# First attention: transposes in threes, three PSUM banks for them and two for the projections

## The chip, the cores and the metric

The kernel runs on one core of a Trainium2 chip. The time is the time of one execution on the device in microseconds (us). The kernel before took 1621.16 us in the median of three runs (1620.36 to 1624.23).

## The reference

The program computes two transformer blocks. The change touches only the first attention, whose part of the reference reads, in short:

```
nq = rms(x @ w_cq);  q = [nq @ w_dq_nope, rope(nq @ w_dq_rope)]            # 16 heads, 32 + 64 wide
ckv = rms(x @ w_ckv); k1 = [ckv @ w_dk_nope, rope(x @ w_krope)/16]; v1 = ckv @ w_dv
sel = the 32 rows of x with the highest x @ w_imp;  ks, vs = sel @ w_selk, sel @ w_selv   (rope on ks)
kw = x @ w_wink (rope);  vw = x @ w_winv
out = g0*attn(q,k1,v1,causal) + g1*attn(q,ks,vs) + g2*attn(q,kw,vw,causal)  # g = softmax of a gate per batch
x = x + layernorm(out @ w_proj)
```

x is 16 batches of 256 rows of 128 numbers, all in f32. The feed-forward layer, the second attention and the mixture of experts that follow are not changed.

## The kernel before, in words

`phase_attend0` handles one batch in each **turn**: a "first" turn that only projects batch 0, a "second" turn (attends batch 0 and projects batch 1), 14 "body" turns (attend b, project b + 1), a "last" turn (attends batch 15) and a short "drain". Batch b's output projection and normalisation (`y`, `add_y`) are done inside the turn that follows it.

A turn has 24 **slots**. In each slot each engine goes through the same list of things in program order; nothing is scheduled at run time, and the order is that in which `body` of each engine writes them. An engine is strictly in order: a wait on a semaphore holds back all that stands behind it on that engine.

Slot s starts with attention **unit** s (a row tile of 32 queries of 4 heads; kinds "hi" with one tile and "lo" with two smaller ones):

- TensorE: `scores(s)` into one of two banks of `psS`, as column groups (four matmuls, each writing 32 partitions and using 32 columns of the array). The keys are `kk`, whose place 0 holds the keys shared by all heads (`k1`).
- VectorE: mask and maximum (L1012), then 1/sum of the unit before (L1019).
- ScalarE: the exponentials (L1128), which wait for the maximum.
- GpSimd: the division by the sum (L867).
- TensorE: `transposes(u)` of the probabilities into a bank of `psT` (two banks). They come in even slots, two units at a time, those of lag 4 and lag 3. ScalarE and VectorE copy them to `pT` (L748, L750), odd units on ScalarE, even units on VectorE.
- TensorE: `values(k)` in slots 14, 17, 22 and 4 of the next turn.

Between them stand the **tasks** of the table `PLAN`: slot number to names. `krot`, `kn`, `qrot`, `qn`, `v_` are projections of 512 columns in all each, `tok` the latent projections, `s2_`, `s2t_`, `p2_` the attention over selected keys, `trq` and `trk` transposes of the normalised latents and of the shared keys. A task writes one bank of `psM`, which has three: `bank(n)` is its number in the order of tasks modulo 3, and before it TensorE waits until the bank is emptied (`bank_emptied`: the copy of the task three places earlier). `qn`, `kn`, `v_`, `s2_`, `p2_` and `trq` are emptied by ScalarE behind that slot's exponentials (`trq` ahead of them), `qrot`, `krot`, `s2t_`, `tok`, `trk` and `y` by VectorE. In odd slots projections are written as column groups (`groups`), in even slots as whole matmuls 128 columns wide (`mm`).

`trk` stands in slot 22; VectorE copies it to place 0 of `kk` (L940) in slot 23, after it has seen the last scores of the batch, since these still read that place. `add_y` on VectorE (L967 to L984) stands in slot 16.

Of the kernel before, what the change touches and what calls it, by code (L numbers as in the profile page):

```python
# [131 lines left out]
def phase_front(nc, sem, io, g):  # L132
# [399 lines left out]
class Turn:  # L532
# [9 lines left out]
    P2_EXP, P2_PROBS = (5, 11), (7, 13)  # L542
# [38 lines left out]
    def bank(self, n):  # L581
        return (self.starts + self.order[n]) % 3
# [50 lines left out]
def phase_attend0(nc, sem, io, g):  # L633
    resid, ident = g["resid"], g["ident"]
    w_q, w_val = g["w_q"], g["w_val"]
    with ExitStack() as stack:
# [8 lines left out]
        sq = ph.sb("sq", [128, 2, QL])  # L645
# [10 lines left out]
        nq = ph.sb("nq", [128, 2, QL])  # L656
        k1tok = ph.sb("k1tok", [128, 2, 128])
# [111 lines left out]
        with nc.Block() as block:  # L769
# [67 lines left out]
            def _(pool):  # L837
# [6 lines left out]
                def body(t):  # L844
                    for s in range(SLOTS):
                        if t.mode == "first" and s == 6:
# [3 lines left out]
                            nc.gpsimd.memset(kk[D0:128, 1:17, :], 0.0).then_inc(kk_zero, 1)  # L850
# [52 lines left out]
            def _(dve):  # L903
# [3 lines left out]
                def task(n, t):  # L907
# [94 lines left out]
                def body(t):  # L1002
# [39 lines left out]
            def _(act):  # L1042
# [67 lines left out]
                def body(t):  # L1110
                    if t.mode == "second":
                        act.wait_ge(selected_stored, SELECTED_DMAS)
                    for s in range(SLOTS):
                        if "trq" in t.tasks(s):
                            task("trq", t)
# [26 lines left out]
                        if s % 2 == 0 and t.stage(s, LAG):  # L1142
                            u, of = t.stage(s, LAG)
                            act.wait_ge(pT_full, of.unit(u))
                            act.wait_ge(o_full, pT_unused(u, of))
                            evacuate(nc.scalar.copy, u).then_inc(evac_odd, 1)
# [10 lines left out]
            def _(pe):  # L1157
# [11 lines left out]
                def task(n, t, wide):  # L1169
# [1569 lines left out]
```

## Time and profile before

| | before |
|---|---|
| median of three runs | 1621.16 us |
| the profiled execution: its time, its span | 1627.4 us, 1625.6 us |
| busy: TensorE, VectorE, ScalarE, GpSimd | 93%, 72%, 62%, 46% |
| first attention: its first projection starts, its last output projection starts | 61.05 us, 1033.85 us |
| mean granted TensorE clock of the execution | 0.963 |

Line numbers such as L1162 are lines of the kernel before. L1162 is the helper `mm`, through which scores, projections and values go; the tile tells which of them it is (`at_psS` scores, `at_psM` tasks, `at_psO` values). The tile form 128*32 is a column group, 128*128 the whole array. The profile counts each f32 matmul of a program line twice (two passes), and a transpose once. A matmul's busy time reaches into its successor's, since they are pipelined: how long one kind of work holds TensorE is read from the start of one row to the start of the next. Busy times are of one execution, and so are all times in the rows.

### The profile page before, as it was taken

The numbers are of one execution on the slowest core, as the hardware profiler recorded it, in microseconds if no ns is written. First come the engines' busy times: TensorE is split into PE (matmuls) and PEld (weight loads), VectorE is DVE, ScalarE is ACT, GpSimd is POOL, SyncE is SP. The second block draws the span as 40 slices with busy tenths as digits, with TensorE's granted clock in tenths as the row PEclk, the third lists the DMA queues.
The fourth block names the chain that finished last, engine by engine and source line by source line (L and its number), as shares of the span: only waits on it lengthen the run. The fifth ranks groups of instructions, "written<-read, shape, count | busy, mean of one in ns | idle before, by whom it ended". The sixth has DMA issues, their size and how long they took to land. (4 is left out here: it accounts for less than half of the span.)

```text
span 1625.6 us, 46173 instructions
## 1 busy us (share of the span) xinstructions
PE 1515.6 (93%) x16268; PEld 988.7 (61%) x16268; DVE 1167.3 (72%) x5053; ACT 1015.1 (62%) x3690; POOL 753.4 (46%) x949
## 2 busy tenths in 40 slices
PE   6799999999999999999999999785799997899997
PEld 4356666666666666666666666554577775566664
DVE  6477777787787787787787787636478775566666
ACT  2277787777777777778778778423677773233331
POOL 3555556555555555555555554204466773100001
PEclk9799999999999999999999999868699999999998
DMA  5442233223223223223223224463000000000000
GB/s 177 130 98 71 55 73 74 58 69 76 61 70 75 61 67 75 63 69 74 62 70 76 60 68 126 162 245 97 1 3 2 2 2 1 7 7 7 14 7 14
DMA packets 77911, 102.89 MB, mean 63 GB/s; under 512 B 27082, under 2 KB 35827, under 8 KB 77171
## 3 DMA queue, kind: packets, MB, share of 16 engines
q1 hardware_dynamic: 77298, 99.42, 22.5%
q8 instruction: 131, 2.15, 0.6%
q14 instruction: 98, 0.79, 0.2%
q10 hardware_dynamic: 384, 0.52, 0.1%
HBM read 34.34 MB, written 6.82 MB: 25 GB/s over the span
## 5 line engine op out<-in xcount | busy, mean ns | idle before, releaser
L1128 ACT ACTIVATE at_p<-at_p,at_nm 128x256 f32<-128x256 f32 (+7 forms) x1024 | 414.6, 409 | 165.6 <-DVE at_nm L1012 162.8
L867 POOL TENSOR_TENSOR at_p<-at_p,at_rz 128x512 f32<-128x512 f32 (+4 forms) x384 | 331.5, 864 | 305.8 <-DVE at_rz L1019 305.7
L1012 DVE CUSTOM_DVE_ANT_0 at_p<-at_psS,at_e_mask 128x256 f32<-128x256 f32 (+7 forms) x1024 | 262.2, 303 | 108.5 <-PE at_psS L1162 107.7
L1162 PE MATMUL at_psS<-at_kk,at_qT 128*32 128x512 f32 (+7 forms) x4096 | 316.0, 409 | 11.2 <-DVE at_kk L940 10.5
L887 POOL TENSOR_TENSOR main_spare<-at_rc,at_rsn 128x512 f32<-128x512 f32 x128 | 163.8, 1280 | 91.5 <-DVE at_rsn L932 91.4
L1261 PEld LDWEIGHTS at_psT<-main_ident,at_p 128*128 128x128 f32 x1536 | 176.4, 140 | 44.6 <-issue 32.9
L1261 PE MATMUL at_psT<-main_ident,at_p 128*128 128x128 f32 x1536 | 200.8, 273 | 1.8 <-POOL at_p L867 1.6
L1128 ACT ACTIVATION_READ_ACCUMULATOR at_p<-at_p,at_nm 128x1 f32 x1024 | 195.8, 191 | 0.0
L2383 ACT ACTIVATE moe_s<-moe_ps,moe_e_b 128x512 f32<-128x512 f32 x80 | 55.0, 687 | 165.4 <-PE moe_ps L2543 165.4
L1162 PEld LDWEIGHTS at_psS<-at_kk,at_qT 128*32 128x32 f32 x4096 | 105.5, 109 | 85.4 <-issue 48.7
L2543 PE MATMUL moe_ps<-main_xT_all,moe_e_w 128*128 128x512 f32 x320 | 152.2, 607 | 0.0
L1162 PE MATMUL at_psM<-at_nqT,l_w_q 96*32 96x256 f32 (+1 forms) x1292 | 138.6, 392 | 0.9 <-ACT at_nqT L1066 0.6
L2017 POOL TENSOR_TENSOR at_p<-at_p,at_rz 128x512 f32<-128x512 f32 (+3 forms) x128 | 89.4, 724 | 65.6 <-DVE at_rz L2105 65.6
L1162 PEld LDWEIGHTS at_psM<-at_nqT,l_w_q 96*32 96x32 f32 (+1 forms) x1292 | 77.7, 128 | 66.4 <-issue 43.5
L2137 ACT ACTIVATE at_p<-at_psS,at_nm 128x32 f32<-128x32 f32 (+7 forms) x256 | 94.5, 387 | 30.4 <-DVE at_nm L2078 29.9
L1162 PE MATMUL at_psM<-main_xT_all,at_e_w_k 128*32 128x256 f32 (+1 forms) x768 | 105.2, 394 | 6.0 <-POOL at_k1tok L841 5.3
L1162 PE MATMUL at_psO<-l_pT,l_val 128*32 128x256 f32 (+1 forms) x2048 | 95.0, 326 | 0.0
L2543 PEld LDWEIGHTS moe_psY<-moe_e_w,moe_hT 128*128 128x128 f32 x512 | 67.1, 195 | 37.5 <-issue 23.0
L748 DVE COPY l_pT<-at_psT 128x512 f32<-128x512 f32 x128 | 87.0, 680 | 1.9 <-PE at_psT L1261 1.2
L1162 PEld LDWEIGHTS at_psM<-main_xT_all,at_e_w_k 128*32 128x32 f32 (+1 forms) x768 | 60.7, 139 | 43.3 <-issue 27.3
L2543 PEld LDWEIGHTS moe_ps<-main_xT_all,moe_e_w 128*128 128x128 f32 x320 | 57.0, 195 | 48.8 <-issue 45.2
L1012 DVE DVE_READ_ACCUMULATOR2_ANT at_nm<- 128x1 f32 x1024 | 84.8, 83 | 0.0
(337 smaller groups left out, 2840.1 us busy)
## 6 DMA issues: line engine op xcount, KB each, us to landing
at_qT<-main_spare SPq DMA_DIRECT2D x504, 64.0 KB, 2.0
at_kk<-main_spare SPq DMA_DIRECT2D x384, 64.0 KB, 2.0
ffn_w<-w SPq DMA_DIRECT2D x10, 1024.0 KB, 12.5
main_spare<-w SPq DMA_DIRECT2D x6, 1024.0 KB, 7.2
ks_dram<-l_pT SPq DMA_DIRECT2D x12, 256.0 KB, 4.1
at_ksb<-ks_dram SPq DMA_DIRECT2D x16, 192.0 KB, 2.7
main_resid<-x SPq DMA_DIRECT2D x8, 256.0 KB, 5.5
main_at_qk<-w_bias SPq DMA_DIRECT2D x1, 2048.0 KB, 13.5
```

Of the source, the lines that this page charges most:

```text
L748: return copy(pT[:, k % 2, 1024:3072].rearrange("p (b x) -> p b x", b=2)[:, :, at - 1024:at - 1024 + 256], bank.rearrange("p (b x) -> p b ...
L867: nc.gpsimd.tensor_tensor(pv, pv, rz[:, r, 0:n_].unsqueeze(2).to_broadcast([128, n_, w]), ALU.mult).then_inc(norm_ready, 1)
L887: nc.gpsimd.tensor_tensor(dst, rc[:, turn % 2, :].rearrange("p (a t) -> p a t", a=2), rsn[:, turn % 2, :].rearrange("p (a t) -> p a t", a= ...
L1012: nc.vector.tensor_tensor_reduce(p[:, s % P_RING, of_p], psS[:, s % 2, of_bank], mask[:, 256 - w:256], -1.0, FLT_MAX, ALU.add, ALU.min, nm ...
L1128: last = nc.scalar.activation(seg, seg, ACT.Exp, bias=nm[:, r, i:i + 1], scale=-1.0, accum_out=z[:, r, i:i + 1])
L1162: return nc.tensor.matmul(out, lhsT, rhs, start=start, stop=stop, skip_group_check=True)
L1261: last = nc.tensor.transpose(psT[:, u % 2, 128 * i:128 * i + 128], p[:, r, block:block + 128], ident[:])
L2017: last = nc.gpsimd.tensor_tensor(pv, pv, rz[:, r, i::2].unsqueeze(2).to_broadcast([128, 2, at.stop - at.start]), ALU.mult)
L2137: last = nc.scalar.activation(p[:, r, h, to], psS[:, 2 * (s % 2) + h, at], ACT.Exp, bias=nm[:, r, 2 * h + i:2 * h + i + 1], accum_out=z[:, ...
L2383: nc.scalar.activation(s1[:, n % 2, :], ps1[:, n % 2, :], ACT.Silu, bias=b1[:, n:n + 1]).then_inc(s_silu, 1)
L2543: return nc.tensor.matmul(out, lhsT, rhs, start=start, stop=stop, skip_group_check=True)
```

## The change

`psT` gets three banks and `psM` two. Transposes stand in every third slot (s % 3 == 2), three units at a time, of lags 5, 4 and 3; the copies of them follow in the same slots on VectorE (even units) and ScalarE (odd units). Every projection is written as column groups, in even slots too. The shared keys have two places in `kk`, used in turn by batch number, `trk` moves to slot 20, and its copy waits for the last scores of the batch before. `PLAN`, `P2_EXP` and `P2_PROBS` move: `s2t_0` 4 to 5, `trq` 6 to 8, `v_10` 11 to 10, `s2t_1` and `p2_01` 10 to 11, `p2_23` 18 to 17. ScalarE's copy of `trq` is no longer taken ahead of the exponentials. `sq` shares `nq`'s memory.

```diff
@@ PLAN @@
-    1: ["s2_01"], 2: ["krot_0"], 3: ["tok"], 4: ["s2t_0"], 6: ["trq", "krot_1"], 7: ["s2_23"], 8: ["kn_01", "v_00"],
-    10: ["s2t_1", "p2_01"], 11: ["v_10"], 12: ["y", "v_01"], 13: ["v_11"], 14: ["qrot_0"], 15: ["qn_0", "qrot_1"],
-    16: ["qn_1"], 17: ["kn_23", "krot_2"], 18: ["p2_23", "qrot_2"], 19: ["qn_2"], 20: ["krot_3"], 21: ["qn_3"],
-    22: ["qrot_3", "trk"],
+    1: ["s2_01"], 2: ["krot_0"], 3: ["tok"], 5: ["s2t_0"], 6: ["krot_1"], 7: ["s2_23"], 8: ["kn_01", "v_00", "trq"], 10: ["v_10"],
+    11: ["s2t_1", "p2_01"], 12: ["y", "v_01"], 13: ["v_11"], 14: ["qrot_0"], 15: ["qn_0", "qrot_1"], 16: ["qn_1"],
+    17: ["kn_23", "krot_2", "p2_23"], 18: ["qrot_2"], 19: ["qn_2"], 20: ["krot_3", "trk"], 21: ["qn_3"], 22: ["qrot_3"],
@@ class Turn @@
-    P2_EXP, P2_PROBS = (5, 11), (7, 13)
+    P2_EXP, P2_PROBS = (6, 12), (8, 14)
@@ bank @@
-        return (self.starts + self.order[n]) % 3
+        return (self.starts + self.order[n]) % 2
@@ last_in_bank @@
-        at = self.order[n] - 3
+        at = self.order[n] - 2
@@ phase_attend0 @@
-        kk = ph.sb("kk", [128, 1 + 16, T])
-        k1 = kk[:, 0, :]
+        kk = ph.sb("kk", [128, 2 + 16, T])
-        psT = ph.ps("psT", [128, 2, 512])
+        psT = ph.ps("psT", [128, 3, 512])
-        psM = ph.ps("psM", [128, 3, 512])
+        psM = ph.ps("psM", [128, 2, 512])
@@ VectorE @@
-                        if t.attends:
-                            dve.wait_ge(scores_full, t.unit(UNITS - 1))
-                        nc.vector.tensor_scalar(k1, bank[:, 0:T], g["kv_scale"][:], None, ALU.mult).then_inc(k1_ready, 1)
+                        if t.follows:
+                            dve.wait_ge(scores_full, t.unit(-1))
+                        nc.vector.tensor_scalar(kk[:, t.pb % 2, :], bank[:, 0:T], g["kv_scale"][:], None, ALU.mult).then_inc(k1_ready, 1)
-                        if s % 2 == 0 and t.stage(s, LAG + 1):
-                            u, of = t.stage(s, LAG + 1)
-                            dve.wait_ge(pT_full, of.unit(u))
-                            dve.wait_ge(o_full, pT_unused(u, of))
-                            evacuate(nc.vector.tensor_copy, u).then_inc(evac_even, 1)
+                        for lag in (LAG + 2, LAG + 1, LAG):
+                            if s % 3 == 2 and t.stage(s, lag):
+                                u, of = t.stage(s, lag)
+                                if u % 2 == 0:
+                                    dve.wait_ge(pT_full, of.unit(u))
+                                    dve.wait_ge(o_full, pT_unused(u, of))
+                                    evacuate(nc.vector.tensor_copy, u).then_inc(evac_even, 1)
@@ ScalarE @@
-                        if "trq" in t.tasks(s):
-                            task("trq", t)
                         for n in t.tasks(s):
-                            if n != "trq":
-                                task(n, t)
+                            task(n, t)
@@ TensorE: scores, transposes, body @@
-                            head = 1 + 4 * j + k
-                            last = mm(bank[32 * j:32 * j + 32, 0:2 * keys_of(i)], qT[:, j, k, 32 * i:32 * i + 32], kk[:, 0:head + 1:head, 0:keys_of(i)])
+                            head, shared = 2 + 4 * j + k, t.b % 2
+                            last = mm(bank[32 * j:32 * j + 32, 0:2 * keys_of(i)], qT[:, j, k, 32 * i:32 * i + 32], kk[:, shared:head + 1:head - shared, 0:keys_of(i)])
-                    pe.wait_ge(evac_even if u % 2 == 0 else evac_odd, t.b * (UNITS // 2) + u // 2)
+                    emptied_unit = UNITS * t.b + u - 3
+                    if emptied_unit >= 0:
+                        pe.wait_ge(evac_even if emptied_unit % 2 == 0 else evac_odd, emptied_unit // 2 + 1)
-                            task(n, t, mm if s % 2 == 0 else groups)
-                        if s % 2 == 0:
-                            for lag in (LAG + 1, LAG):
+                            task(n, t)
+                        if s % 3 == 2:
+                            for lag in (LAG + 2, LAG + 1, LAG):
                                 if t.stage(s, lag):
                                     transposes(*t.stage(s, lag))
```

The order of TensorE's instructions before, in slots 18 to 20 (scores of units 18, 19 and 20, `p2_23`, `qrot_2`, `qn_2`, `krot_3` and the transposes):

```order
L1162 MATMUL at_psS<-at_kk,at_qT 32x512 x4
L1223 MATMUL at_psM<-main_ident,at_p 128x128 x4
L1162 MATMUL at_psM<-at_nqT,l_w_q 128x256 x2
L1261 MATMUL at_psT<-main_ident,at_p 128x128 x8
L1162 MATMUL at_psS<-at_kk,at_qT 32x320 x4
L1162 MATMUL at_psM<-at_nqT,l_w_q 32x256 x8
L1162 MATMUL at_psS<-at_kk,at_qT 32x192 x4
L1162 MATMUL at_psS<-at_kk,at_qT 32x256 x4
L1162 MATMUL at_psM<-main_xT_all,at_e_w_k 128x256 x2
L1261 MATMUL at_psT<-main_ident,at_p 128x128 x8
```

The same slots after the change:

```order
L1159 MATMUL at_psS<-at_kk,at_qT 32x512 x4
L1159 MATMUL at_psM<-at_nqT,l_w_q 32x256 x8
L1159 MATMUL at_psS<-at_kk,at_qT 32x320 x4
L1159 MATMUL at_psM<-at_nqT,l_w_q 32x256 x8
L1159 MATMUL at_psS<-at_kk,at_qT 32x192 x4
L1159 MATMUL at_psS<-at_kk,at_qT 32x256 x4
L1159 MATMUL at_psM<-main_xT_all,at_e_w_k 32x256 x8
L1183 MATMUL at_psM<-main_ident,at_k1tok 128x128 x2
L1260 MATMUL at_psT<-main_ident,at_p 128x128 x12
```

Slot 18 has lost its transposes and `p2_23`, slot 20 has twelve transposes instead of eight and `trk` ahead of them. The array changes from column groups to its whole width once in these slots where it did so twice.

VectorE in slots 16 and 17 of a body turn before (maxima of unit 16, 1/sum, `add_y` in four rows, a copy of transposed probabilities, maxima of unit 17):

```order
L1012 ISA at_nm 128x1
L1019 RECIPROCAL at_rz<-at_z 128x2
L967 TENSOR_SCALAR at_yn<-main_y,main_y_mv,at_yrstd 128x128 x2
L972 TENSOR_TENSOR main_resid<-main_resid,at_yn 128x256
L980 BN_STATS at_row_stats<-main_resid 128x6 x2
L984 BN_AGGR main_row_mv<-at_row_stats 128x2 x2
L748 COPY l_pT<-at_psT 128x2x256
L1012 ISA at_p,at_nm<-at_psS,at_e_mask 128x32
```

The same place after:

```order
L1008 ISA at_nm 128x1
L1015 RECIPROCAL at_rz<-at_z 128x2
L965 TENSOR_SCALAR at_yn<-main_y,main_y_mv,at_yrstd 128x128 x2
L970 TENSOR_TENSOR main_resid<-main_resid,at_yn 128x256
L978 BN_STATS at_row_stats<-main_resid 128x6 x2
L982 BN_AGGR main_row_mv<-at_row_stats 128x2 x2
L1008 ISA at_p,at_nm<-at_psS,at_e_mask 128x32
```

The copy of slot 16 is gone; two such copies now stand behind `krot_2` in slot 17. `add_y` has kept its place ahead of the maxima of unit 17.

TensorE in slot 17 after the change (scores of unit 17, `kn_23`, `krot_2`, `p2_23`, transposes, the start of `values`):

```order
L1159 MATMUL at_psS<-at_kk,at_qT 32x64 x4
L1159 MATMUL at_psS<-at_kk,at_qT 32x128 x4
L1159 MATMUL at_psM<-main_xT_all,at_e_w_k 32x256 x16
L1220 MATMUL at_psM<-main_ident,at_p 128x128 x4
L1260 MATMUL at_psT<-main_ident,at_p 128x128 x12
L1159 MATMUL at_psO<-at_p2T,at_vsd 32x256 x4
```

Before, the sixteen matmuls of `kn_23` and `krot_2` were followed at once by those into `at_psO`.

## Rows read from the trace of the kernel before

**Rows 1.** Windows: one whole turn; us, busy time and instructions by engine, clock.

```profile
442.50:502.29 59.79, 59.07 (x745) 37.31 (x745) 47.28 (x222) 45.53 (x176) 33.69 (x38) 1.00 0.28 68
```

**Rows 2.** Timeline, TensorE: slots 19 to 21; start us, us, operation.

```profile
430.77 0.75 PE L1162 MATMUL at_psS<-at_kk,at_qT 128*32 128x320 f32 x8
431.33 1.05 PE L1162 MATMUL at_psM<-at_nqT,l_w_q 96*32 96x256 f32 x16
432.19 0.94 PE L1162 MATMUL at_psS<-at_kk,at_qT 128*32 128x192 f32 x16
433.07 1.13 PE L1162 MATMUL at_psM<-main_xT_all,at_e_w_k 128*128 128x256 f32 x4
434.03 1.04 PE L1261 MATMUL at_psT<-main_ident,at_p 128*128 128x128 f32 x8
435.00 0.85 PE L1162 MATMUL at_psS<-at_kk,at_qT 128*32 128x384 f32 x8
435.67 1.05 PE L1162 MATMUL at_psM<-at_nqT,l_w_q 96*32 96x256 f32 x16
436.54 0.94 PE L1162 MATMUL at_psS<-at_kk,at_qT 128*32 128x448 f32 x8
```

**Rows 3.** Timeline, TensorE: slot 23 and slot 0 of the next turn.

```profile
441.31 0.51 PE L1162 MATMUL at_psS<-at_kk,at_qT 128*32 128x64 f32 x16
442.50 1.06 PE L1162 MATMUL at_psS<-at_kk,at_qT 128*32 128x512 f32 x8 [0.68 <-DVE at_kk L940]
```

**Rows 4.** Timeline, TensorE: slots 16, 17 and the start of 18.

```profile
420.85 0.94 PE L1162 MATMUL at_psS<-at_kk,at_qT 128*32 128x448 f32 x8
...
423.65 0.54 PE L1162 MATMUL at_psS<-at_kk,at_qT 128*32 128x64 f32 x16
424.01 1.91 PE L1162 MATMUL at_psM<-main_xT_all,at_e_w_k 128*32 128x256 f32 x32
425.73 0.61 PE L1162 MATMUL at_psO<-at_p2T,at_vsd 128*32 128x256 f32 x8
...
427.46 1.04 PE L1162 MATMUL at_psS<-at_kk,at_qT 128*32 128x512 f32 x8
```

**Rows 5.** Timeline, VectorE: slots 16 and 17.

```profile
422.37 0.38 DVE L1012 CUSTOM_DVE_ANT_0 at_p<-at_psS,at_e_mask 128x224 f32<-128x224 f32 x1
...
423.06 1.61 DVE L967 TENSOR_SCALAR at_yn<-main_y,main_y_mv,at_yrstd 128x128 f32<-128x128 f32 x2
...
425.85 0.66 DVE L748 COPY l_pT<-at_psT 128x512 f32<-128x512 f32 x1
426.43 0.18 DVE L1012 CUSTOM_DVE_ANT_0 at_p<-at_psS,at_e_mask 128x32 f32<-128x32 f32 x1
```

**Rows 6.** Timeline, ScalarE: slots 16 and 17.

```profile
422.79 0.48 ACT L1128 ACTIVATE at_p<-at_p,at_nm 128x224 f32<-128x224 f32 x1 [1.56 <-DVE at_nm L1012]
...
423.74 0.58 ACT L1072 ACTIVATE main_spare<-at_psM 128x512 f32<-128x512 f32 x1
...
427.94 0.56 ACT L1079 COPY main_spare<-at_psM 128x512 f32<-128x512 f32 x1
```

**Rows 7.** Timeline, VectorE: slots 4, 8 and 20.

```profile
392.00 0.67 DVE L944 TENSOR_REDUCE at_m<-at_psM 128x16 f32<-128x512 f32 x1
...
393.31 0.68 DVE L748 COPY l_pT<-at_psT 128x512 f32<-128x512 f32 x1
...
401.84 0.25 DVE L1012 CUSTOM_DVE_ANT_0 at_p<-at_psS,at_e_mask 128x96 f32<-128x96 f32 x1
...
433.20 0.26 DVE L1012 CUSTOM_DVE_ANT_0 at_p<-at_psS,at_e_mask 128x96 f32<-128x96 f32 x1 [0.69 <-PE at_psS L1162]
```

**Rows 8.** Timeline, ScalarE: slot 8.

```profile
403.64 0.56 ACT L1079 COPY main_spare<-at_psM 128x512 f32<-128x512 f32 x1
404.11 0.68 ACT L1089 ACTIVATE l_val<-at_psM,at_rv 128x512 f32<-128x512 f32 x1
```

**Rows 9.** Windows: the first turn; columns as in rows 1.

```profile
61.00:88.00 27.00, 22.17 (x148) 11.67 (x149) 12.24 (x30) 6.11 (x22) 15.48 (x18) 0.75 0.66 185
```

More of the change, by code:

```diff
@@ L744, in evacuate @@
             k, i = u // 6, TILES[u % 6][0]
-            bank = psT[:, u % 2, :]
+            bank = psT[:, u % 3, :]
             if KIND[u % 6] == "hi":
@@ L1006, in body @@
                     for s in range(SLOTS):
-                        if t.projects and s == SLOTS - 1:
-                            task("trk", t)
                         if t.attends and s < UNITS:
@@ L1022, in body @@
                         for n in t.tasks(s):
-                            if n not in ("tok", "trk"):
+                            if n != "tok":
                                 task(n, t)
@@ L1141, in body @@
                             nc.scalar.activation(p2[:, i, :], p2[:, i, :], ACT.Exp).then_inc(e2_ready, 1)
[L1142 to L1146, printed above, removed]
+                        for lag in (LAG + 2, LAG + 1, LAG):
+                            if s % 3 == 2 and t.stage(s, lag):
+                                u, of = t.stage(s, lag)
+                                if u % 2 == 1:
+                                    act.wait_ge(pT_full, of.unit(u))
+                                    act.wait_ge(o_full, pT_unused(u, of))
+                                    evacuate(nc.scalar.copy, u).then_inc(evac_odd, 1)
                         if t.values_group(s):
@@ L1167, in groups, with task @@
                     return last
-                def task(n, t, wide):
+                def task(n, t):
                     bank = psM[:, t.bank(n), :]
@@ L1176, in task @@
                         for i in range(2):
-                            last = wide(bank[:, 192 * i:192 * i + 192], xT[:, 128 * i:128 * i + 128], w_tok[:])
+                            last = groups(bank[:, 192 * i:192 * i + 192], xT[:, 128 * i:128 * i + 128], w_tok[:])
                     if n == "trq":
@@ L1189, in task @@
                         for half in range(2):
-                            last = wide(bank[:, T * half:T * half + T], w_q[:, 1 + half, int(n[-1]), :], nqT[:])
+                            last = groups(bank[:, T * half:T * half + T], w_q[:, 1 + half, int(n[-1]), :], nqT[:])
                     if n[:2] == "qn":
                         for i, part in enumerate((0, 3)):
-                            last = wide(bank[:, T * i:T * i + T], w_q[:, part, int(n[-1]), :], nqT[:])
+                            last = groups(bank[:, T * i:T * i + T], w_q[:, part, int(n[-1]), :], nqT[:])
                     if n[:4] == "krot":
                         for half in range(2):
-                            last = wide(bank[:, T * half:T * half + T], w_k[:, 1 + half, int(n[-1]), :], xT)
+                            last = groups(bank[:, T * half:T * half + T], w_k[:, 1 + half, int(n[-1]), :], xT)
                     if n[:2] == "kn":
                         for i in range(2):
-                            last = wide(bank[:, T * i:T * i + T], w_k[:, 0, int(n[-2]) + i, :], xT)
+                            last = groups(bank[:, T * i:T * i + T], w_k[:, 0, int(n[-2]) + i, :], xT)
                     if n[:2] == "v_":
                         a, i = int(n[2]), int(n[3])
-                        last = wide(bank, xTv[:, 128 * i:128 * i + 128], w_val[:, a, :])
+                        last = groups(bank, xTv[:, 128 * i:128 * i + 128], w_val[:, a, :])
                     if n in ("s2_01", "s2_23"):
@@ L1228, in task @@
                             for k in range(4):
-                                last = wide(bank[:, C * i:C * i + C], oT[:, k, 128 * i:128 * i + 128], w_out[:, k, :], k == 0, k == 3)
+                                last = groups(bank[:, C * i:C * i + C], oT[:, k, 128 * i:128 * i + 128], w_out[:, k, :], k == 0, k == 3)
                     last.then_inc(misc_full, 1)
@@ L1288, in body @@
                         for n in t.tasks(s):
-                            task(n, t, mm if s % 2 == 0 else groups)
-                        if s % 2 == 0:
-                            for lag in (LAG + 1, LAG):
+                            task(n, t)
+                        if s % 3 == 2:
+                            for lag in (LAG + 2, LAG + 1, LAG):
                                 if t.stage(s, lag):
```

12 lines of the change are left out of this document (6 added, 6 removed).

## The prediction

> **What bounds the kernel now.** I read the page's shares first, then the busy time of one turn, then TensorE's timeline from start to start, and last the timelines of VectorE and ScalarE at the places where the change makes TensorE wait for them.
>
> One body turn takes 59.79 us, from scores(0) to scores(0) of the next, at full clock, and TensorE is busy for 59.07 of it; VectorE has 47.28, ScalarE 45.53, GpSimd 33.69 [rows 1]. The reader is to see that the next row of TensorE nearly always begins where the last one's work is done, so what one block takes is the distance of two starts. By this reading scores of 320, 384 columns take 0.56 and 0.67, a grouped pair of 256 columns 0.86 to 0.87, and eight transposes 0.97 [rows 2]; the small "lo" scores (64 and 128 columns) 0.36 [rows 4]. TensorE is the bound, and a microsecond of waiting or work on it in a turn is a microsecond of the span, fourteen times in body turns.
>
> **What the change gives back.** (1) *Fewer changes of the array's shape.* Transposes need the whole width, scores are column groups. Scores grow by 0.11 per 64 columns, so 448 columns should take 0.78; where a wide matmul follows they take 0.88 (432.19 to 433.07), 0.10 more. The wide pair that follows a group takes 0.96 against 0.87 for the same pair in groups, 0.09 more. On the way back, scores of 384 columns pay nothing. The last transposes before them I take 0.1 too long as well, since eight take 0.97 and nothing else stands between them and the scores [rows 2]. That is about 0.3 us per round trip. Twelve per turn become eight (slots 2, 5, ..., 23): 4 x 0.3 = 1.2 us. Its ends are 0.2 and 0.35 a trip, 0.8 to 1.4 us a turn.
>
> The Trainium skill says the same of the direction: "TensorEngine Tiling (Array Packing)", Key Properties, has it that changing the tiling mode, not just the tile, drains TensorE. The trace agrees, at some 0.3 us for there and back.
>
> (2) *The wait for the shared keys.* scores(0) of the next turn starts 1.19 us after the last scores, which take 0.36 [rows 3, 4]. The 0.83 us between are the wait for VectorE's copy of k1. With two places and `trk` two slots earlier this copy is done some ten us ahead. Next in line would be VectorE's maxima of unit 22, which come earlier too. So 0.83 us per turn, which makes 2.03 with (1).
>
> (3) *Grouped projections in even slots* cost nothing: 0.87 in groups, 0.96 or 0.87 wide. `y` alone is unusual, 64 small matmuls of 128 columns. The "lo" scores issue sixteen in 0.36, 23 ns each [rows 4], so 64 would need 1.4, below its column time of 1.7 (eight times 128 columns at 0.11 per 64 gives 1.76). The values issue 40 in 1.73 (425.73 to 427.46), 43 ns each, which would make 2.8 us. I take the near one, nothing; the far end is +1.0 a turn.
>
> **What it adds: waits for a bank.** With two banks a task waits until the copy of the task two places ahead is done; with three it was three places. Mostly that is a slot or more and free. In three places it is not.
>
> *Slot 17*, order `kn_23`, `krot_2`, `p2_23`: `p2_23` waits for ScalarE's copy of `kn_23`, in its own slot. I count from the end of `qrot_1`, at 420.85 before [rows 4]. From there to the maxima of unit 16 1.52 (VectorE still turns `qrot_1`); from these to the maxima of unit 17 the maxima, 1/sum and `add_y`, 425.85 - 422.37 = 3.48, without the copy that stood there [rows 5]; from these to the start of the copy of `kn_23` 427.94 - 426.43 = 1.51, and 0.56 for it [rows 5, 6]: 7.07 us. TensorE meanwhile has scores(16) 0.77, `qn_1` 0.87, scores(17) 0.36, `kn_23` and `krot_2` 1.72 (424.01 to 425.73): 3.72. It waits 3.35 us, some 0.6 of them already at `krot_2`, for the copy of `qn_1` (422.37 + 1.95 [rows 5, 6]). Before, the same copy was as late, but `values` (1.73) and scores(18) lay ahead of `p2_23`, which waited for `qn_1` instead. Behind `p2_23` on TensorE stand twelve transposes, `values(1)` and all further scores: nobody can take its place. The second turn has no `add_y` (2.79 of the 3.48 [rows 5]): 0.56 there.
>
> *Slot 8*, order `kn_01`, `v_00`, `trq`: `trq` waits for the copy of `kn_01`, behind the four exponentials of unit 8. Maxima start 1.01 after the scores of this shape (433.20 to 432.19 [rows 2, 7]) and the copy ends 2.27 after them (404.11 - 401.84 [rows 7, 8]): 3.28. TensorE asks for it after 0.78 + 0.87 + 0.86 = 2.51. So 0.8 us at least. It is more, as VectorE arrives late: slot 5 now holds the maxima, `tok`, `s2t_0` (393.31 - 392.00 = 1.31 [rows 7]) and two copies of 0.66, where `s2t_0` and a copy had slot 4. These 1.97 us in one stretch, less the 0.4 that three sets of transposes instead of two give it, push maxima(6), `krot_1` and maxima(7) back by some 1.5 us, then the exponentials of unit 7, the copy of `s2_23` behind them, for which `v_00` waits. Far end 2.8; I take 2.2.
>
> *Slot 11*: `p2_01` waits for the copy of `v_10`, written one slot before. In a slot of 448 columns maxima start 1.0 after the scores and the copy ends 1.95 later [rows 5, 6]: 2.95. TensorE asks at 0.77 + 0.86 + 0.36 + 0.5 (`s2t_1`) = 2.5. That is 0.45; 0 to 0.9, and I take 0.6, since ScalarE has two copies of transposes in slot 8 right ahead.
>
> `trk` in slot 20 waits for `qn_2` and should just be in time. The transposes' own waits (bank of three units earlier, three slots ago) cost nothing.
>
> The sum for a body turn: 3.35 + 2.2 + 0.6 - 2.03 = +4.1 us. Fourteen: +57. The second turn: 0.56 + 2.2 + 0.6 - 2.03 = +1.3. The last turn has no projections for another batch and gains its round trips: -1. First turn: `tok` waits for `krot_0`'s copy, long done; 0. In all +57. The profiled execution took 1627.4, and would take about 1685; against the median of 1621.16 it is 1678 us. The sum is of waits and of differences of starts in one execution, and transfers to the median as a difference.
>
> **Rivals.**
> *A. Only the waits that the order alone forces.* Slot 17 as above, slot 8 at 0.8, slot 11 at 0, as VectorE's lateness is absorbed: 4.15 - 2.03 = +2.1 a turn, fourteen times, +30: 1651. For it: VectorE has 12 us free in a turn. Against: the free time lies in other slots.
> *B. The other side: ScalarE and VectorE come early enough.* All of the copies that TensorE would wait for stand behind exponentials, so if these two engines, with eight instead of twelve points at which they wait for transposes, run ahead by over 3 us at slot 17, the bank waits vanish and what is left is 15 x 2.03 = -30: 1591. It decides at waits below 2.03 a turn. Against it: they cannot run ahead of scores(16) and scores(17), and from scores(16) on the chain above has no slack that I see but `add_y`'s 2.79.
> *C. The clock falls.* Waits of 3 us in a turn of TensorE. The first turn, with idle stretches, shows a mean clock of 0.75 [rows 9], that is half its 27 us at 1.2 GHz, 6.8 us lost. If half as much is lost in each body turn: +3.4 each, 1678 + 47 = 1725. Against it: TensorE works at once afterwards, and in a body turn the clock is 1.00 [rows 1] despite its wait of 0.83.
> The Trainium skill ("TensorE: Matmul & The Clock Gate", Why this matters for your kernels) has it that idle gaps between bursts of matmuls bring the clock back to half; by it C would hold if the wait in slot 17 counts as such a gap.
>
> **Chances and range.** The forecast (1665 to 1702) 0.54; A (1635 to 1665) 0.25; C 0.05; B 0.11; and 0.05 that waits and gains cancel (1616 to 1635, half of it within 0.3%, half slower). A difference below 0.3%, 5 us, is what a measurement can't tell. Slower 0.86, same 0.03, faster 0.11. The range is 1640 to 1702: it leaves out B, C and the cancelling case, some 0.2; the likeliest case alone has 1665 to 1702, from 1.0 us a turn less to 1.7 more (round trips 0.2 each, slot 8 and slot 11 at their far ends, part of `y`'s).
>
> **What would show it.** A body turn of some 64 us; TensorE idle ahead of `p2_23` (L1220) by 2.7 us, ahead of `krot_2` by 0.6, ahead of `v_00` or `trq` (L1178) by 2 in all, ahead of `p2_01` by 0.5, each released by ScalarE's copies; no more wait for `at_kk`; transposes twelve at a time with 1.4 us from start to start; clock 1.00. I am wrong if TensorE's `p2_23` starts right behind `krot_2`, if a body turn is below 60 us, or if the waits stand elsewhere.

## The result and the profile after

The kernel after took 1716.32 us in the median of four runs (1715.5 to 1719.16), the kernel before 1622.7 us in four runs beside it (1620.36 to 1624.45). The ratio is 1.0581, with a 95% interval of 1.056 to 1.0602. The forecast was 1678 us with a range of 1640 to 1702: the direction was right, the size was not, and the time lies 14 us beyond the upper end.

The head of the profile page of the kernel after, with busy times as shares of the span and, in 40 slices, the granted TensorE clock in tenths:

```profile
span 1714.8 us, 51161 instructions
PE 1530.3 (89%) x18764; PEld 979.0 (57%) x18764; DVE 1181.4 (69%) x5053; ACT 1012.5 (59%) x3690; POOL 749.9 (44%) x949
PEclk9899999999999999999999999978679999999999
```

TensorE is busy for 14.7 us more than before (1515.6), although it computes the same, and yet for a smaller share of a longer span. The clock row stands at 9 in every slice of the first attention but its first turn, as a slice of 43 us hides what a few microseconds do. The mean granted clock of the execution was 0.963 and is now 0.944. That small figure turns out to be nearly a third of the loss.

From one output projection `y` to the next, a turn took 59.79 us before. In the kernel after, 13 turns take between 65.47 and 66.82 us, 66.02 in the mean: 6.2 us more each. One of the shorter ones, all engines:

```profile
core 0: us, PE busy (x) PEld busy (x) DVE busy (x) ACT busy (x) POOL busy (x), PEclk, DMA share, GB/s
414.35:479.82 65.47, 59.72 (x902) 36.85 (x901) 48.23 (x219) 45.34 (x177) 33.54 (x39) 0.97 0.26 63
```

Against [rows 1], where TensorE was busy for 59.07 of 59.79 us, 5.75 us now lie idle, and the clock is 0.97. TensorE's timeline of that turn, slots 7 to 11 and then 17, shows the bank waits (columns: start, busy, engine, line, operation, out<-in, count, and in brackets the idle time before it with its releaser):

```profile
428.26 1.05 PE L1159 MATMUL at_psM<-at_qT,at_ksb 96*32 96x256 f32 x16
429.52 0.96 PE L1159 MATMUL at_psS<-at_kk,at_qT 128*32 128x192 f32 x16 [0.21 <-DVE at_nm L1008]
430.85 1.07 PE L1159 MATMUL at_psM<-main_xT_all,at_e_w_k 128*32 128x256 f32 x16 [0.36 <-DVE at_rsn L930]
432.52 1.07 PE L1159 MATMUL at_psM<-l_w_val,main_xT_all 128*32 128x512 f32 x8 [0.60 <-ACT at_s2T L1101]
434.49 0.42 PE L1178 MATMUL at_psM<-main_ident,at_nq 128*96 128x128 f32 x2 [0.90 <-ACT main_spare L1077]
434.75 1.48 PE L1260 MATMUL at_psT<-main_ident,at_p 128*128 128x128 f32 x12
436.15 1.60 PE L1159 MATMUL at_psS<-at_kk,at_qT 128*32 128x384 f32 x16
...
438.88 0.65 PE L1213 MATMUL at_psM<-main_ident,at_s2T 128*128 128x128 f32 x4
440.01 0.66 PE L1220 MATMUL at_psM<-main_ident,at_p 128*128 128x128 f32 x4 [0.48 <-ACT l_val L1087]
...
455.74 0.52 PE L1159 MATMUL at_psS<-at_kk,at_qT 128*32 128x64 f32 x16
456.07 1.05 PE L1159 MATMUL at_psM<-main_xT_all,at_e_w_k 128*32 128x256 f32 x16
457.64 1.07 PE L1159 MATMUL at_psM<-main_xT_all,at_e_w_k 128*32 128x256 f32 x16 [0.52 <-ACT main_spare L1070]
461.24 1.12 PE L1220 MATMUL at_psM<-main_ident,at_p 128*128 128x128 f32 x4 [2.53 <-ACT main_spare L1077]
462.15 2.45 PE L1260 MATMUL at_psT<-main_ident,at_p 128*128 128x128 f32 x12
464.52 0.64 PE L1159 MATMUL at_psO<-at_p2T,at_vsd 128*32 128x256 f32 x8
```

The reader is to see two things. First, seven rows of this turn begin with a wait, among them every one that was forecast: `krot_2` 0.52, `p2_23` (L1220) 2.53, `v_00` and `trq` (L1178) 0.60 and 0.90, `p2_01` 0.48. No row waits for `at_kk` any more. Second, behind the longest wait the same work takes 1.7 to 1.8 times as long: `p2_23` holds TensorE for 0.91 us (461.24 to 462.15), in slot 11 for 0.50 (440.01 to 440.51), and twelve transposes for 2.37 (462.15 to 464.52), in slot 8 for 1.40 (434.75 to 436.15). The granted clock says why. TensorE alone, in three pieces around that wait (length, busy, clock, DMA share, GB/s):

```profile
458.00:461.20 3.20, 0.71 (x16) 0.92 0.34 82
461.24:464.50 3.26, 3.26 (x16) 0.56 0.43 104
464.50:468.00 3.50, 3.50 (x65) 1.00 0.40 98
```

Near full clock in the wait, 0.56 for the 3.26 us behind it (nearly all at 1.2 GHz, half of full), then full again. In the next turn the low stretch is longer, 6.4 us at 0.55, which is why turns differ by up to 1.4 us although this wait is 2.52 to 2.54 us in every one.

VectorE and ScalarE around slot 17, with the rows that read accumulators left out:

```profile
455.64 0.38 DVE L1008 CUSTOM_DVE_ANT_0 at_p<-at_psS,at_e_mask 128x224 f32<-128x224 f32 x1
...
456.34 1.62 DVE L965 TENSOR_SCALAR at_yn<-main_y,main_y_mv,at_yrstd 128x128 f32<-128x128 f32 x2
457.99 0.43 DVE L970 TENSOR_TENSOR main_resid<-main_resid,at_yn 128x256 f32<-128x256 f32 x1
...
459.14 0.16 DVE L1008 CUSTOM_DVE_ANT_0 at_p<-at_psS,at_e_mask 128x32 f32<-128x32 f32 x1
...
459.34 0.32 ACT L1124 ACTIVATE at_p<-at_p,at_nm 128x32 f32<-128x32 f32 x1 [1.75 <-DVE at_nm L1008]
...
460.62 0.56 ACT L1077 COPY main_spare<-at_psM 128x512 f32<-128x512 f32 x1
```

The chain is the one that the prediction counted from [rows 5, 6]: maxima of unit 16, `add_y`, maxima of unit 17 (3.50 us from one to the other, 3.48 forecast), exponentials, the copy of `kn_23`, which starts 1.48 us behind these maxima (1.51 forecast).

The waits of TensorE from 88 to 1130 us (in all, times, longest):

```profile
PE at_psM L1220 <- ACT main_spare L1077: 36.1, 15, 2.5
PE at_psM L1178 <- ACT main_spare L1077: 13.5, 15, 0.9
PE at_psM L1159 <- ACT at_s2T L1101: 9.0, 15, 0.6
PE at_psM L1220 <- ACT l_val L1087: 8.6, 16, 1.3
PE at_psM L1159 <- ACT main_spare L1070: 7.8, 15, 0.5
PE at_psM L1159 <- DVE at_rsn L930: 5.5, 15, 0.4
```

Five of these six, 75 of 80.5 us, are ended by ScalarE, an engine that is busy for 59% of the span.

### The profile page after: what moved, and what is told of

Read it like the earlier page. It is cut to its first block and busy times, and to the rows that moved or that the text cites. A ratio compares the mean times of both kernels' runs of the same rounds, so it can differ in the third digit from the quotient of the medians.

```text
span 1714.8 us, 51161 instructions
## 1 busy us (share of the span) xinstructions
PE 1530.3 (89%) x18764; PEld 979.0 (57%) x18764; DVE 1181.4 (69%) x5053; ACT 1012.5 (59%) x3690; POOL 749.9 (44%) x949
## 5 line engine op out<-in xcount | busy, mean ns | idle before, releaser
L1260 PE MATMUL at_psT<-main_ident,at_p 128*128 128x128 f32 x1536 | 208.2, 289 | 0.3 <-ACT l_pT L746 0.2
L1260 PEld LDWEIGHTS at_psT<-main_ident,at_p 128*128 128x128 f32 x1536 | 185.2, 150 | 18.2 <-issue 11.2
L1159 PEld LDWEIGHTS at_psS<-at_kk,at_qT 128*32 128x32 f32 x4096 | 110.6, 110 | 101.0 <-issue 58.3
L1159 PE MATMUL at_psM<-at_nqT,l_w_q 96*32 96x256 f32 x2048 | 134.4, 389 | 3.5 <-ACT main_spare L1077 3.0
L1159 PE MATMUL at_psM<-main_xT_all,at_e_w_k 128*32 128x256 f32 x1536 | 102.8, 387 | 21.3 <-ACT main_spare L1070 7.8
L1159 PEld LDWEIGHTS at_psM<-at_nqT,l_w_q 96*32 96x32 f32 x2048 | 67.0, 112 | 75.7 <-issue 37.5
L1159 PEld LDWEIGHTS at_psM<-main_xT_all,at_e_w_k 128*32 128x32 f32 x1536 | 46.4, 111 | 70.7 <-DVE at_rsn L930 16.3
L1159 PEld LDWEIGHTS at_psO<-l_pT,l_val 128*32 128x32 f32 x2048 | 65.8, 113 | 36.2 <-issue 5.5
```

The source lines that it names most:

```text
L1159: return nc.tensor.matmul(out, lhsT, rhs, start=start, stop=stop, skip_group_check=True)
L1260: last = nc.tensor.transpose(psT[:, u % 3, 128 * i:128 * i + 128], p[:, r, block:block + 128], ident[:])
```

## The experiments

All ratios are to the kernel before, timed on the same chip. Turns are read from `y` to `y`. The theory was: the added time is bank waits in slots 8, 11 and 17 that the new table makes, and behind the wait in slot 17 a low clock worth some 2 us a turn; the keys and the threes give about 2 us back. Its rivals: the long wait is `add_y`'s and goes with it; the clock costs nothing that is not waited for anyway; two banks cost, whatever the table.

**`e1_addy19`: `add_y` out of the chain of slot 17.**

```diff
-    LATENTS, KEY_ROTATION, ADD_Y = 4, 5, 16
+    LATENTS, KEY_ROTATION, ADD_Y = 4, 5, 19
```

> The changed kernel with ADD_Y = 19 instead of 16 (VectorE's add_y three slots later, in front of no task). Theory: in slot 17 TensorE waits for ScalarE's copy of kn_23, which is late by add_y, and the granted clock falls after that wait. Then p2_23 is reached at once, the clock stays at 1.00, and only about 0.6 us at krot_2 is left; some 0.7 us may come back at qn_3. 14 turns x (2.1 + about 1.9) less: 1659 us (1645 to 1675). Rival: the wait and the clock have another origin (the three sets of transposes, the grouped projections): 1716, no change, or the wait moves to slot 19 to 21 in full.

Measured: 1691.52 us, ratio 1.0397 (1.0368 to 1.0426), a turn of 64.00 us. The wait at `p2_23` fell from 2.53 to 0.67, and the clock of the turn is 1.00. But a new wait stands in slot 21, where `qn_3` asks for the bank of `krot_3`. TensorE, then VectorE of this kernel:

```profile
464.10 0.85 PE L1159 MATMUL at_psS<-at_kk,at_qT 128*32 128x384 f32 x8
466.52 1.07 PE L1159 MATMUL at_psM<-at_nqT,l_w_q 96*32 96x256 f32 x16 [1.57 <-DVE at_rsn L930]
...
461.16 1.97 DVE L965 TENSOR_SCALAR at_yn<-main_y,main_y_mv,at_yrstd 128x128 f32<-128x128 f32 x2
...
465.13 0.67 DVE L928 TENSOR_TENSOR at_rc<-at_psM,at_e_rope_k 128x512 f32<-128x512 f32 x1
465.72 0.74 DVE L930 TENSOR_TENSOR at_rsn<-at_psM,at_e_rope_k 128x256 f32<-128x256 f32 x2
```

VectorE's rotation of `krot_3` comes behind `add_y` and the maxima of unit 20, and with two banks TensorE needs it one slot later. The expectation missed by half of the gain: the 1.9 us of slot 17 that `add_y` made were nearly all paid again in slot 21 (1.57 idle). For the wait its rival was right, for the clock it was not. What came back, 2.02 us a turn, is the size of the clock's price. TensorE is idle for 5.45 us of this turn, hardly less than the 5.75 of the kernel after, and the clock stays at 1.00: the fall does not go by how much of a turn is idle.

**`e2_filler`: work in place of the wait.** Twenty small grouped matmuls ahead of `p2_23`, into the bank of `psT` that the transposes write next. They change nothing in what is computed and only keep TensorE at work.

```diff
+                    if n == "p2_23" and t.mode == "body":
+                        filler(t, 5)
```

> The changed kernel, with 20 grouped matmuls of 256 columns (some 2.2 us of work whose result is overwritten) on TensorE while it waits ahead of p2_23 in body turns; p2_23 itself can start no earlier. Theory: the wait stays as long, but the clock does not fall after it, so only the price of the clock is saved, about 1.9 us a turn: 1689 us (1680 to 1700). Rival: the price of the slow stretch is not the clock's or the fall does not depend on what TensorE does in the wait: 1716.

Measured: 1691.06 us, ratio 1.0395 (1.0369 to 1.042), a turn of 64.09 us with the clock at 1.00. The copy that `p2_23` waits for is not sooner, and 0.38 us of idle time remain behind the filler. Adding work made the turn 1.93 us shorter. That is the price of the low clock: 14 times 1.93 are 27 of the 94 us.

**`e3_p2late`: nobody asks early.** `p2_23` in slot 20, ahead of the transposes there, `trk` in 23; two banks, threes and groups stay.

```diff
-    17: ["kn_23", "krot_2", "p2_23"], 18: ["qrot_2"], 19: ["qn_2"], 20: ["krot_3", "trk"], 21: ["qn_3"], 22: ["qrot_3"],
+    17: ["kn_23", "krot_2"], 18: ["qrot_2"], 19: ["qn_2"], 20: ["krot_3", "p2_23"], 21: ["qn_3"], 22: ["qrot_3"], 23: ["trk"],
```

> The changed kernel with another table: p2_23 in slot 20 behind krot_3, trk in slot 23; add_y stays in slot 16 and as late as before. Theory: nothing in slot 17 needs kn_23's copy in its own slot any more, so 2.7 us of wait and about 1.9 of clock go: 14 x 4.6 less, 1652 us (1640 to 1668). Rival: it is VectorE's lateness (add_y) that TensorE must wait for somewhere in slots 17 to 20 whatever the order: 1700 or more.

Measured: 1650.64 us, ratio 1.0142 (1.0112 to 1.0171), a turn of 61.48 us, 4.54 less than after. Less the clock's 1.93, the wait itself was worth 2.6. VectorE and ScalarE are busy for the same time (48.13 and 45.14 us a turn, 48.24 and 45.35 after); only the moment at which TensorE asks is another.

**`e7_p2_18`: the entry back in its old slot.**

```diff
-    17: ["kn_23", "krot_2", "p2_23"], 18: ["qrot_2"],
+    17: ["kn_23", "krot_2"], 18: ["p2_23", "qrot_2"],
```

> The kernel after with one entry of the table moved: p2_23 from the end of slot 17 to the head of slot 18, where it stood before. Two banks and the threes stay. Theory (the loss of slot 17 comes from asking for the bank ahead of scores(18) and values(17)): TensorE has about 2.6 us of other work ahead of p2_23 then, so its wait of 2.7 us nearly goes (0 to 0.5 left), the wait at krot_2 stays, and with the long wait the low clock behind it goes too (1.9): a body turn of 61.4 us (61.2 to 62.0), ratio to the kernel before 1.014 (1.011 to 1.022), as with p2_23 in slot 20. Rival (two banks themselves cost, wherever the entry stands, since the copy of krot_2 on VectorE now stands between): the wait moves to qrot_2 or p2_23 in slot 18, the turn stays above 63.5 us, ratio over 1.03.

Measured: 1660.06 us, ratio 1.0232 (1.0208 to 1.0257), a turn of 61.80 us. The wait and the low clock are gone, as expected; the ratio is 0.001 above the expected range. In the turn it is 0.32 over `e3_p2late`: `p2_23` is whole matmuls between scores and a grouped `qrot_2` here, an extra change of the array's shape. TensorE in slot 18 of this kernel:

```profile
509.44 1.04 PE L1159 MATMUL at_psS<-at_kk,at_qT 128*32 128x512 f32 x8
510.42 0.66 PE L1220 MATMUL at_psM<-main_ident,at_p 128*128 128x128 f32 x4
511.00 1.07 PE L1159 MATMUL at_psM<-at_nqT,l_w_q 96*32 96x256 f32 x16
511.89 0.72 PE L1159 MATMUL at_psS<-at_kk,at_qT 128*32 128x320 f32 x8
```

The scores take 0.98 where in `e3_p2late` they take 0.86, `p2_23` 0.58 where 0.49, `qrot_2` 0.89 where 0.86: 0.24 us for there and back. The wait of 0.2 us for a bank that stands in slot 20 of `e3_p2late` stands at `qn_2` in slot 19 here. Some 4 us more lie ahead of the first `y`, most of them in the first turn, where 48 grouped matmuls behind a wait of 2.98 us for the copy of `kn_23` show 5.35 us at a clock of 0.50. In `e3_p2late` that wait is 2.39, and they show 2.86 us at 1.00.

**`e8_slot8`: slot 8 relieved.** `e3_p2late`, with `v_00` in slot 9 and `v_10` behind it.

```diff
-    8: ["kn_01", "v_00", "trq"], 10: ["v_10"],
+    8: ["kn_01", "trq"], 9: ["v_00", "v_10"],
```

> The kernel after with p2_23 in slot 20 and trk in slot 23, as in the earlier run (turn 61.48 us), and v_00 moved from slot 8 to slot 9 with v_10 behind it, so that slot 8 holds kn_01 and trq alone. It sizes what is left of slot 8 (2.8 us by start distances in the kernel after). Theory: of the 2.8 the parts in slot 8 behind kn_01 (0.8 and 1.0) shrink to one wait of 0.6 to 0.8, for the copy of s2_23, and the parts at scores(8) and kn_01 (0.4 each) stay: 1.0 to 1.5 less, and slot 11 loses its wait of 0.6 too, since v_10 is a slot earlier: a turn of 59.4 to 60.0 us, ratio 0.996 to 1.004. Rival (VectorE's long stretch in slot 5 holds all of slot 8 back and the wait only moves into slot 9): 61.0 to 61.5 us, ratio 1.010 to 1.015.

Measured: 1622.27 us, ratio 0.9992 (0.9974 to 1.0009), a turn of 59.68 us, 1.80 less than `e3_p2late`. `trq` now waits 0.60, `p2_01` no longer. With four table entries moved (`p2_23`, `trk`, `v_00`, `v_10`), the change costs nothing any more. One turn of it:

```profile
476.00:535.68 59.68, 57.83 (x904) 35.53 (x900) 47.44 (x220) 44.92 (x177) 33.62 (x38) 1.00 0.28 68
```

Of the 1.85 us of idle time that remain, 1.71 stand ahead of `krot_2`, `kn_01`, `trq` and scores(8); TensorE's busy 57.83 is 1.24 below that of [rows 1].

**`e5_banks`: two banks of `psM` alone**, in the kernel before.

```diff
-        return (self.starts + self.order[n]) % 3
+        return (self.starts + self.order[n]) % 2
-        psM = ph.ps("psM", [128, 3, 512])
+        psM = ph.ps("psM", [128, 2, 512])
```

> The kernel before with two banks of psM instead of three and nothing else (its own table, transposes in twos). Theory: two banks alone cost little, since in the old table each copy is done before the task two places on is reached, but for 0.2 us at p2_23: 1626 us (1621 to 1636). It is two banks together with the new table that cost. Rival: two banks are too few for any table of these tasks: 1680 or more.

Measured: 1638.85 us, ratio 1.0074 (1.0048 to 1.0101), a turn of 60.70 us, 0.91 more than before, a little above what was expected. Its waits:

```profile
PE at_psM L1181 <- DVE at_krt L916: 7.2, 15, 1.7
PE at_psM L1162 <- DVE at_p L947: 6.9, 16, 0.6
```

The old table stands two banks with 0.9 us a turn. The new one, with transposes in threes, stands them with some 7 us of waits, and four moves in it (`e8_slot8`) take 4.4 of them away. The lost bank alone costs little; the order in which it is asked for costs the rest.

**`e4_keys`: the shared keys' second place alone**, in the kernel before.

```diff
-                        if t.attends:
-                            dve.wait_ge(scores_full, t.unit(UNITS - 1))
+                        if t.follows:
+                            dve.wait_ge(scores_full, t.unit(-1))
-                        nc.vector.tensor_scalar(k1, bank[:, 0:T], ...)
+                        nc.vector.tensor_scalar(kk[:, t.pb % 2, :], bank[:, 0:T], ...)
```

> The kernel before with only the second place for the shared keys (the copy of trk waits for the last scores of the batch before, not of this one). Theory: the 0.83 us ahead of scores(0) go and nothing else is late there: 15 x 0.83 = 12.4 us less than the kernel before, a ratio of 0.992 (0.990 to 0.995). Rival: VectorE's maxima of unit 22 are next and just as late, since the copy still stands ahead of those of unit 23: ratio 1.000.

Measured: 1613.69 us, ratio 0.9938 (0.9923 to 0.9953), a turn of 58.90 us: 0.89 less, where the prediction had 0.83.

**`e6_groups`: column groups in all slots alone**, in the kernel before.

```diff
-                            task(n, t, mm if s % 2 == 0 else groups)
+                            task(n, t, groups)
```

> The kernel before with every projection in column groups, in even slots too. Theory: the change of the array's shape is only moved from the projection to the transposes behind it, and y (1.88 wide, 1.74 in the changed kernel) gains a little: 0 to 0.3 us a turn, ratio 0.997 to 1.000. Rival: four times as many matmuls and weight loads cost issue time: ratio 1.003 or more.

Measured: 1622.74 us, ratio 0.9983 (0.9967 to 1.0), a turn of 59.78 us. It costs nothing and gives nothing, as forecast. In the kernel after, `y` in groups holds TensorE from 442.80 to 444.54, 1.74 us for 64 matmuls: 27 ns each, and the near one of the two prices was right.

**`b1`: the change with a table made for two banks.** Each task is put so that the copy of the one two places ahead is over when it asks.

```diff
+    1: ["tok"], 2: ["krot_0"], 4: ["s2_01"], 5: ["s2t_0"], 6: ["krot_1"], 7: ["s2_23"], 8: ["kn_01", "trq"], 9: ["v_00", "v_10"],
+    11: ["s2t_1", "p2_01"], 12: ["y", "v_01"], 13: ["v_11"], 14: ["qrot_0"], 15: ["qrot_1", "qn_0"], 16: ["qn_1"],
+    17: ["kn_23", "krot_2"], 18: ["qrot_2"], 19: ["qn_2"], 20: ["krot_3", "p2_23"], 21: ["qn_3"], 22: ["qrot_3"], 23: ["trk"],
-    LATENTS, KEY_ROTATION, ADD_Y = 4, 5, 16
+    LATENTS, KEY_ROTATION, ADD_Y = 2, 3, 16
```

> The changed kernel with a table made for two banks: tok 1, krot_0 2, s2_01 4, s2t_0 5, krot_1 6, s2_23 7, kn_01 and trq 8, v_00 and v_10 9, s2t_1 and p2_01 11, qrot_1 ahead of qn_0 in 15, p2_23 behind krot_3 in 20, trk 23; latents in slot 2, key rotation in slot 3. Theory: nearly all 7 us of bank waits of a turn go, and what the three parts of the change give back is left, some 2.5 us a turn: a turn of 57.3 to 57.8, ratio 0.978 (0.972 to 0.985). Rival: threes and groups gain nothing beyond the keys, and waits pop up elsewhere: ratio 0.990 or more.

Measured: 1608.2 us, ratio 0.9901 (0.9869 to 0.9932), a turn of 58.53 us: faster than before, but outside the expected range and at the edge of the rival's, since two waits are left (shown below, for `b2`). The turn is only 0.37 us shorter than that of `e4_keys`.

**`b2`: `b1`, and in the first turn `kn_23` from slot 12 to slot 6**, away from the place where its copy stands behind the issuing of eight DMAs on ScalarE.

```diff
-    6: ["trq"], ... 12: ["kn_23", "krot_3"],
+    6: ["trq", "kn_23"], ... 12: ["krot_3"],
```

> b1 and in the first turn kn_23 moved from slot 12 to slot 6, behind trq, so that its copy no longer stands behind the eight DMA issues of ScalarE in slot 10. Theory: the wait of 3.0 us in the first turn goes: 2 to 3 us less than b1. Rival: the first turn is bound by VectorE's rotations: no difference.

Measured: 1601.2 us, ratio 0.9865 (0.9838 to 0.9891), 1.35% faster than the kernel before and, by the two ratios (0.9865 of 1.0581), 6.8% faster than the kernel after. The gain over `b1` is 7.0 us where 2 to 3 were expected: in the profiled executions the low clock behind that wait is gone with it (0.60 from 84.14 to 91.80 us in `b1`, 1.00 from 85.52 to 93.00 us in `b2`). All that waits on TensorE in a body turn of it:

```profile
444.56 1.07 PE L1159 MATMUL at_psM<-at_qT,at_ksb 96*32 96x256 f32 x16 [0.54 <-DVE at_krt L914]
454.69 0.42 PE L1178 MATMUL at_psM<-main_ident,at_nq 128*96 128x128 f32 x2 [0.21 <-ACT at_s2T L1101]
```

**`b3`: `b2` with the rotation of the latents' keys one slot earlier**, to take the first of these two away.

```diff
-    LATENTS, KEY_ROTATION, ADD_Y = 2, 3, 16
+    LATENTS, KEY_ROTATION, ADD_Y = 2, 2, 16
```

> The variant with the table made for two banks and kn_23 earlier in the first turn (58.53 us a turn, ratio 0.9865), with one number changed: VectorE's rotation of the latents' keys in slot 2 instead of 3, behind that slot's copies on VectorE's own order, so that the bank of tok is empty when s2_01 asks for it in slot 4. Theory (s2_01 waits 0.65 us a turn for that copy and nothing else is late): a turn of 57.9 us (57.8 to 58.1), ratio 0.981 (0.978 to 0.984). Rival (VectorE waits in slot 2 for the latents on ScalarE and is late for the maxima of unit 3): no gain, 58.5 us or more.

Measured: 1637.31 us, ratio 1.0082 (1.0057 to 1.0108): 2.2% slower than `b2`, and more than the rival had. VectorE's and TensorE's rows:

```profile
462.81 0.29 DVE L911 TENSOR_TENSOR at_krt<-at_psM,at_e_rope_t 128x128 f32<-128x128 f32 x1 [2.74 <-ACT at_k1tok L1060]
463.02 0.34 DVE L914 TENSOR_TENSOR at_krt<-at_psM,at_e_rope_t 128x64 f32<-128x64 f32 x2
...
464.87 0.68 DVE L746 COPY l_pT<-at_psT 128x512 f32<-128x512 f32 x1
...
463.42 1.07 PE L1159 MATMUL at_psM<-at_qT,at_ksb 96*32 96x256 f32 x16 [0.50 <-DVE at_krt L914]
465.61 0.93 PE L1159 MATMUL at_psO<-at_p2T,at_vsd 128*32 128x256 f32 x8 [1.12 <-DVE l_pT L746]
```

And two whole turns of it, all engines:

```profile
423.50:485.00 61.50, 59.54 (x904) 36.47 (x900) 46.89 (x220) 45.20 (x177) 33.59 (x38) 0.97 0.28 67
731.00:791.30 60.30, 57.84 (x904) 35.39 (x900) 46.91 (x220) 45.05 (x177) 33.58 (x38) 1.00 0.28 68
```

VectorE stands 2.74 us for ScalarE's part of the latents; the wait of `s2_01` stays, and the copy that `values` needs has become late as well. The last two rows show the clock apart from all else: two turns of one execution, the same program and the same two waits, one with a low clock behind them (61.49 us from `y` to `y`), one without (60.35). The turn at full clock has a third wait, 0.51 us at `s2t_0`, which the slower work covers in the other. So the clock costs 1.14 us net in such a turn, and eight of 13 turns are such.

## Why the prediction was wrong in size and right in direction

**The step that failed: the clock.** The forecast left the clock of a body turn at 1.00 and added up waits alone. The low clock was a rival of its own with a chance of 0.05, "against it: TensorE works at once afterwards". TensorE does, and the first 3.3 to 6.4 us of that work run at half clock. The wait of 0.83 us at the turn's start [rows 3], which was taken as proof that waits do no harm, shows only that this one doesn't; the new one has 2.53 us of idle time behind 0.52, with 1.07 us of work between them. The rival was priced at 3.4 us a turn from [rows 9] and it is 1.93 (`e2_filler`). The error was less in that price than in treating it as another outcome: it is a term of the sum that hangs on the wait, and the wait was taken as near certain. Put in with its measured size, 14 x 1.93 = 27 us, the forecast would have been 1705.
The Trainium skill ("TensorE: Matmul & The Clock Gate", Why this matters for your kernels) has idle gaps between bursts of matmuls bring the clock back to half. This case's trace agrees for the wait in slot 17: 0.56 granted behind 2.53 us of idle time.

**The waits without the clock** were 7.0 us a turn against 6.15 forecast. They are read as the prediction reads TensorE, from start to start, each against the same work where nothing waits. By place:
- Slot 17: forecast 3.35. `kn_23` takes 1.57 to the start of `krot_2` where 0.86 is usual, and `krot_2` 3.60 to `p2_23` where 0.98 is usual: 0.71 and 2.62, 3.3 together. Right, and by the very chain. Only the cause is wider than `add_y`: without it, the wait moved to slot 21 (`e1_addy19`).
- Slot 8: forecast 2.2, bounds 0.8 to 2.8. 0.40 ahead of scores(8), 0.57 at `kn_01`, 0.81 at `v_00` and 1.00 at `trq` make 2.8, of which 2.07 are idle in four rows. Right place and mechanism; the value lay at the far end. The wait at `kn_01`, ended by VectorE, was not expected by itself.
- Slot 11: forecast 0.6, measured 0.7 (0.48 idle).
- `trk`: forecast "just in time"; it starts 1.18 behind `krot_3` where transposes start 0.98 behind one, so it came 0.2 late. `p2_23`, which stands in its place in `e3_p2late`, is as late.

**The gains**, forecast 2.03, were 2.7. The keys gave 0.89 (0.83 forecast). A turn of the new order less its waits is 64.09 - 7.0 = 57.1 (`e2_filler`, whose turn has the clock at 1.00). The same reading gives 59.68 - 2.6 = 57.1 in `e8_slot8` and 58.53 - 1.4 = 57.1 in `b2`. A turn of `e4_keys`, where TensorE is idle for only 0.04 us, is 58.90. So the four round trips, with 0.15 for `y` in groups, gave 1.8 us, some 0.4 each where 0.3 was forecast and 0.35 was the upper end. This is an estimate from three kernels and not a run by itself; the one trip that `e7_p2_18` adds costs 0.24.
The Trainium skill ("TensorEngine Tiling (Array Packing)", Key Properties) has a change of the tiling mode drain TensorE; these readings agree with that and put 0.24 to 0.4 us on there and back.

So the sum of a body turn without the clock is 7.0 - 2.7 = +4.3 against +4.1. That these two agree is partly luck: the waits were put 0.9 too low and the gains 0.7 too low. With the clock it is the measured +6.2.

**The first turns** were another miss. The first was forecast at 0 and took 2.4 to 3.9 us more. scores(0) of the second turn starts at 90.39, before at 88.01, although the first projection starts 1.53 earlier. In slot 13 `qn_2` waits 3.00 us for the copy of `kn_23`, which stands behind 5.93 us of DMA issues on ScalarE, and the low clock follows there too. ScalarE, then TensorE after:

```profile
78.09 5.93 ACTq L1117 DMA_DIRECT2D at_qT<-main_spare  x8
84.06 0.58 ACT L1077 COPY main_spare<-at_psM 128x512 f32<-128x512 f32 x1 [7.25 <-issue]
...
84.70 4.48 PE L1159 MATMUL at_psM<-at_nqT,l_w_q 96*32 96x256 f32 x48 [3.00 <-ACT main_spare L1077]
```

The step took `tok`'s wait as the only one of that turn; the table of the first turn was not changed, but its banks were. `b2` got 7 us back against `b1` by moving that one entry. From scores(0) of the second turn to the first `y` the kernel after takes 88.1 us, the one before 81.6. The forecast holds 2.7 of these 6.5 (1.3 for the second turn, and 2.2 + 0.6 - 0.83 - 0.6 for slots 0 to 12 of the next), so 3.8 were missed there. Among them is a wait of 1.23 us at `krot_1` in slot 6 of the second turn, for VectorE's rotation of the latents' keys, that the sum does not have. With the clock's 27, the first turn's 2.4 and 14 x 0.2 in the body turns that makes 36 of the 38 us between forecast and result.

**The rivals.** A (VectorE's lateness absorbed, 1651) is refuted by slot 8's four waits. B (early engines, 1591) is refuted in the kernel after; its time is nearly reached by `b2`, not by engines that run ahead but by asking later. C is what happened, together with the forecast and not in its place.

What stays open: what makes the low stretch 3.3 us in one turn and 6.4 in the next, and why it comes in only eight turns of `b3`, is not shown by these runs. Nor is the threes' effect measured alone, as no kernel had them with three banks for the projections.

## What to carry to other kernels

When a buffer is taken away, the table that was tuned for it has to be made anew: go through every task, name the copy it now waits for and the engine queue in which that copy stands, and put other work between. Price a wait of TensorE with what stands behind it as well: 2.5 us idle cost another 1.9 at half clock, and that belongs into the sum with the wait, not beside it as another case. An engine with 40% free time (ScalarE here) can still end nearly all waits, since it is the place in its queue that is late and not the engine.

## What the runs showed of the hardware

- The granted clock fell to 0.56 behind waits of 0.52 and 2.53 us, was low for 3.3 to 6.4 us of full work and cost 1.9 us a turn (`e2_filler`). Behind waits of 0.50 and 1.12 us (`b3`) it fell in eight turns of 13. Behind the 0.6 and 0.9 of slot 8, the 1.57 of slot 21 in `e1_addy19` and the 2.39 in the first turn of `e3_p2late` it did not, so the length of the wait alone does not tell.
- Twenty needless matmuls in a wait made the kernel 1.8% faster (ratios to the kernel before of 1.0395 and 1.0581).
- TensorE's idle time understates a wait: rows behind one are longer, since nothing overlaps their start. In a turn of `e1_addy19` TensorE is busy for 58.55 us at full clock, in one of `e8_slot8` for 57.83, with the same work.
